# Table of the first part over 567 segments, and two chunks of 1,024 backward rows beside each flow chunk of the second loop

**Profiler page.** The page is one execution under the profiler, slowest core; times in us unless marked ns, Lnnn a source line. Parts: engine busy times, 40 slices in busy tenths (PEclk is TensorE's granted clock), DMA queues, the critical chain, the costliest instruction groups (busy, mean ns, idle before and its releaser), DMA issues. The chain is left out here.

```text
span 16836.8 us, 273584 instructions
## 1 busy us (share of the span) xinstructions
PE 10243.6 (61%) x48669; PEld 7826.2 (46%) x48669; DVE 8772.0 (52%) x25769; ACT 3241.0 (19%) x9736; POOL 12055.9 (72%) x12770
## 2 busy tenths in 40 slices
PE   4555555554555545545566666666666777777779
PEld 3444444444444444444444444444444555555558
DVE  5555555556555555555544443344444555555557
ACT  1222222222000000000222222222222222222221
POOL 6777777774777777777277777777777777777770
PEclk6666666666555555555588888888888999999999
DMA  2111111113111111111111111111112333333334
GB/s 42 16 16 16 16 15 15 15 15 73 15 15 15 15 15 15 15 15 15 20 42 43 43 43 43 43 43 43 43 43 46 70 69 69 69 69 69 69 68 130
DMA packets 1865979, 653.60 MB, mean 39 GB/s; under 512 B 1596040, under 2 KB 1696568, under 8 KB 1865146
## 3 DMA queue, kind: packets, MB, share of 16 engines
q0 software_dynamic: 401952, 415.22, 11.2%
q1 hardware_dynamic: 1462072, 236.31, 8.9%
q10 hardware_dynamic: 1922, 1.72, 0.1%
HBM read 535.75 MB, written 149.80 MB: 41 GB/s over the span
## 5 line engine op out<-in xcount | busy, mean ns | idle before, releaser
L1069 PE MATMUL conv_agg<-conv_wx,conv_hot 128*128 128x193 f32 (+1 forms) x12544 | 3980.1, 493 | 3935.9 <-DVE conv_wx L993 3935.9
L1069 PEld LDWEIGHTS conv_agg<-conv_wx,conv_hot 128*128 128x128 f32 x12544 | 3299.5, 310 | 4616.2 <-DVE conv_wx L993 3480.2
L1443 POOL DMA_INDIRECT backward_rows<-flow_bwd,flow_idx x3136 | 3078.9, 982 | 959.2 <-issue 956.1
L959 POOL DMA_INDIRECT conv_rows<-h_rows,conv_srci x3136 | 2959.3, 944 | 1047.3 <-issue 920.9
L1454 POOL DMA_INDIRECT flow_qp<-qp_rows,flow_srci x3136 | 2999.8, 957 | 963.2 <-issue 799.8
L959 POOL DMA_INDIRECT conv_rows<-in_x,conv_srci x3136 | 2963.0, 945 | 993.5 <-issue 940.3
L1652 PE MATMUL flow_hid_p<-flow_qp,ident 128*128 128x512 f32 x1568 | 1071.0, 771 | 1553.9 <-DMA flow_qp<-qp_rows,flow_srci 1552.3
L985 DVE TENSOR_TENSOR Z<-Z,conv_agg 64x193 f32 (+1 forms) x1568 | 518.2, 330 | 2846.1 <-PE conv_agg L1069 2841.3
L1584 ACT ACTIVATE flow_hot_t<-flow_hot_p 128x512 f32<-128x512 f32 x784 | 468.2, 597 | 6055.6 <-PE flow_hot_p L1635 6047.9
L993 DVE TENSOR_TENSOR conv_wx<-conv_rows,conv_wgt_p 128x768 f32<-128x768 f32 (+1 forms) x1568 | 1392.5, 888 | 459.8 <-DMA conv_rows<-h_rows,conv_srci 338.6
L1041 ACT ACTIVATE conv_wgt_p<-conv_logw 128x24 f32<-128x24 f32 (+1 forms) x1568 | 301.5, 192 | 6378.2 <-DVE conv_logw L1020 6378.2
(11 more groups left out here) (319 smaller groups left out, 14548.3 us busy)
## 6 DMA issues: line engine op xcount, KB each, us to landing
Z<-backward_rows SPq DMA_DIRECT2D x334, 264.0 KB, 2.8
bwd_rows<-backward_rows SPq DMA_DIRECT2D x196, 264.0 KB
conv_rows<-in_x,conv_srci POOLq DMA_INDIRECT x3136, 2.4
conv_rows<-h_rows,conv_srci POOLq DMA_INDIRECT x3136, 2.4
flow_qp<-qp_rows,flow_srci POOLq DMA_INDIRECT x3136
backward_rows<-flow_bwd,flow_idx POOLq DMA_INDIRECT x3136
conv_srci<-edges_src SPq DMA_DIRECT2D x1568, 2.0 KB
conv_dsti<-edges_dst SPq DMA_DIRECT2D x1568, 2.0 KB
```

The lines of the kernel that those rows point to most:

```text
L959: pool.indirect_dma_start(out=rows[u][:, j, :], out_offset=None, in_=table[:, :], in_offset=bass.IndirectOffsetOnAxis(ap=srci[u][:, j:j + ...
L1069: last = nc.tensor.matmul(agg[u][:, 0:W], hot[u][:, j, :], wx[u][:, j, :], start=(j == 0), stop=(j == T - 1))
L1443: pool.indirect_dma_start(out=bwd_dram[:, :], out_offset=bass.IndirectOffsetOnAxis(ap=idx[u][:, j:j + 1].bitcast(U32), axis=0), in_=bwd[u] ...
```

**Old kernel.**

| what | value |
|---|---|
| median of 3 runs | 16838.04 us (16837.26 to 16844.57) |
| the profiled execution | 16838.54 us, span 16836.8 us |
| PE (matmul) busy | 10243.6 us, 61% |
| PEld (weight load) busy | 7826.2 us, 46% |
| DVE busy | 8772.0 us, 52% |
| ACT busy | 3241.0 us, 19% |
| POOL busy | 12055.9 us, 72% |

**Task.**

```python
src = jax.random.randint(jax.random.fold_in(_gk, 2), (400000,), 0, 12500, jnp.int32)
dst = jax.random.randint(jax.random.fold_in(_gk, 3), (400000,), 0, 12500, jnp.int32)
_o = jnp.argsort(dst, stable=True)
src = src[_o]
dst = dst[_o]
...
past, future = (edge_index[0], edge_index[1])
x_p = x[past]
x_f = x[future]
flow_fwd = jnp.concatenate([x_f, x_p, edge_attr], axis=1)
flow_bwd = jnp.concatenate([x_p, x_f, edge_attr], axis=1)
flow_total_in = jnp.concatenate([flow_fwd, flow_bwd], axis=0)
flow_processed = _mlp(flow_total_in, Wf1, bf1, Wf2, bf2)
dest = jnp.concatenate([future, past], axis=0)
flow_total = jax.ops.segment_sum(flow_processed, dest, num_segments=x.shape[0])
return _mlp(flow_total, Wn1, bn1, Wn2, bn2)
```

**Change tried.**

`EARLY_ROWS` goes from 64 to 81, so the first part's table covers 567 segments (290,304 edges) and the second's covers 109,696 edges. About 214 flow chunks are then left for the second loop, and each takes two table chunks instead of one: two loads of 1,024 rows, two key additions, two one-hots, two groups of eight matmuls and two additions to F. There are four row buffers instead of two; the one-hot buffers stay two, but one for each half of a flow chunk rather than one for each flow chunk. The table of source counts is laid out over 96 + 32 partitions, and the tables' capacity goes from 512 to 640 entries.

```diff
-EARLY_ROWS = 64
+EARLY_ROWS = 81
+TALLY_ROWS = 96
 EARLY_SEGS = SQ * EARLY_ROWS
 EA1 = EARLY_SEGS * CH
 EB = E - EA1
-EARLY_EP, LATE_EP = EA1 // EARLY_ROWS, EB // EARLY_ROWS
+EARLY_EP, LATE_EP = EA1 // TALLY_ROWS, EB // (P - TALLY_ROWS)
...
-        NCT, NCS = table_chunks(CH), table_chunks(CHS)
+        NCT, NCS = table_chunks(CH), shared_chunks()
...
+        clo = [own.enter_context(nc.sbuf_tensor(f"{tag}_clo{n}", [P, TS], FP32)) for n in range(4)]
+        chot = two("chot", [P, TS, P])
...
+                for h in range(2):
+                    off = sp.value_load(crow_off[0:1, bass.ds(4 * c + 2 * u + h, 1)], min_val=0, max_val=EA1)
+                    sp.dma_start(crows[2 * u + h].rearrange("p t w -> p (t w)"),
+                                 bwd_dram[bass.ds(off, CHS), :].rearrange("(p t) w -> p (t w)", t=TS)).then_inc(cloaded[u], 16)
...
-                nc.vector.tensor_tensor(f, f, sum_p[u][0:FW, P:2 * P], ALU.add).then_inc(cadded[u], 1)
+                for h in range(2):
+                    b = dve.value_load(crow_blk[0:1, bass.ds(4 * c + 2 * u + h, 1)], min_val=0, max_val=NB)
+                    if h:
+                        dve.wait_ge(cadded[u], 2 * c + 1)
+                    f = F[:, bass.ds(b * P, P)]
+                    nc.vector.tensor_tensor(f, f, sum_p[u][0:FW, (h + 1) * P:(h + 2) * P], ALU.add).then_inc(cadded[u], 1)
...
-                    nc.vector.tensor_scalar(clo[u][:, :], crows[u][:, :, BW - 1], cless_first[:, bass.ds(2 * c + u, 1)],
-                                            None, ALU.add).then_inc(clo_ready[u], 1)
+                    dve.wait_ge(cloaded[u], (c + 1) * 32)
+                    for h in range(2):
+                        nc.vector.tensor_scalar(clo[2 * u + h][:, :], crows[2 * u + h][:, :, BW - 1],
+                                                cless_first[:, bass.ds(4 * c + 2 * u + h, 1)], None, ALU.add).then_inc(clo_ready[u], 1)
...
-                    dve.wait_ge(clo_ready[u], c + 1)
-                    if started(c):
-                        dve.wait_ge(csum_done[u], c)
-                    nc.vector.tensor_tensor(chot[u], cols_p[:, P:2 * P].unsqueeze(1).to_broadcast([P, TS, P]),
-                                            clo[u][:, :].unsqueeze(2).to_broadcast([P, TS, P]), ALU.is_equal).then_inc(chot_ready[u], 1)
+                    dve.wait_ge(clo_ready[u], 2 * c + 2)
+                    for h in range(2):
+                        nc.vector.tensor_tensor(chot[h][:, :, :], cols_p[:, P:2 * P].unsqueeze(1).to_broadcast([P, TS, P]),
+                                                clo[2 * u + h][:, :].unsqueeze(2).to_broadcast([P, TS, P]), ALU.is_equal).then_inc(chot_ready[u], 1)
...
             def early_sums(c, u, i):
-                pe.wait_ge(chot_ready[u], c + 1)
                 pe.wait_ge(added[u], 2 * i)
-                for j in range(TS):
-                    last = nc.tensor.matmul(sum_p[u][0:FW, P:2 * P], crows[u][:, j, 0:FW], chot[u][:, j, :], start=(j == 0), stop=(j == TS - 1))
+                for h in range(2):
+                    pe.wait_ge(chot_ready[u], 2 * c + 1 + h)
+                    for j in range(TS):
+                        last = nc.tensor.matmul(sum_p[u][0:FW, (h + 1) * P:(h + 2) * P], crows[2 * u + h][:, j, 0:FW],
+                                                chot[h][:, j, :], start=(j == 0), stop=(j == TS - 1))
                 last.then_inc(csum_done[u], 1)
```

More of the change, by code:

```diff
@@ L54, in table_chunks, with shared_chunks @@
     return -(-most_chunks(ch) // P) * P
+def shared_chunks():
+    return -(-4 * MAX_SHARED // P) * P
 SEGS = -(-E // CH)
@@ L161, in build @@
         shared_at = spare_z + 6 * NCS
[L162 to L165, removed]
+        shared_rows = [Z[:, shared_at + u * TS * BW:shared_at + (u + 1) * TS * BW].rearrange("p (t w) -> p t w", t=TS) for u in range(4)]
+        shared_at += 4 * TS * BW
         jump = Z[:, shared_at:shared_at + NB1]
@@ L217, in build @@
         flow(nc, go, "flow", s_src, s_dst, s_ea16, qp_dram, bwd_dram, Z, F, wt, ident, col, col2, ones, ones_b,
-             lower_b, upper_b, first[1], jump, ea16_copied, (off_s, blk_s, less_first_s, shared_rows, shared_hot), *by_target)
+             lower_b, upper_b, first[1], jump, ea16_copied, (off_s, blk_s, less_first_s, shared_rows), *by_target)
         backward_sums(nc, go, "bwd", bwd_dram, F, col, off_s[:, NCS:2 * NCS], blk_s[:, NCS:2 * NCS], less_first_s[:, NCS:2 * NCS], loops)
@@ L528, in block_tables @@
 def block_tables(nc, tag, below, begin, jump, col, ones, tab_i, tab_f, row_off, row_blk, to_row, loops, wt, wh, bias_h, wn2_h, ident):
-    ch, CQ = CHS, table_chunks(CHS) // P
+    ch, CQ = CHS, shared_chunks() // P
     with ExitStack() as own:
@@ L564, in _ @@
             link = chained(dve, vec)
-            nc.vector.tensor_scalar(below[:, 0:NB1], below[:, 0:NB1], float(EARLY_EP), 0.5, ALU.add, ALU.mult).then_inc(halved, 1)
+            nc.vector.tensor_scalar(below[:, 0:NB1], below[:, 0:NB1], float(LATE_EP), 0.5, ALU.add, ALU.mult).then_inc(halved, 1)
             nc.vector.memset(wh[:, :], 0.0).then_inc(blank, 1)
@@ L609, in _ @@
             pe.wait_ge(halved, 1)
-            nc.tensor.matmul(total_p[:, 0:NB1], ones[0:EARLY_ROWS, :], below[0:EARLY_ROWS, 0:NB1], start=True, stop=True)
-            nc.tensor.matmul(late_p[:, 0:NB1], ones[EARLY_ROWS:P, :], below[EARLY_ROWS:P, 0:NB1],
+            nc.tensor.matmul(total_p[:, 0:NB1], ones[0:TALLY_ROWS, :], below[0:TALLY_ROWS, 0:NB1], start=True, stop=True)
+            nc.tensor.matmul(late_p[:, 0:NB1], ones[TALLY_ROWS:P, :], below[TALLY_ROWS:P, 0:NB1],
                              start=True, stop=True).then_inc(totals, 1)
@@ L912, in gmm_sums @@
             space, thr, diff = tally
-            src_f, junk = space[:, 0:EARLY_EP], space[:, EARLY_EP:2 * EARLY_EP]
-            src_i = space[:, 2 * EARLY_EP:3 * EARLY_EP].bitcast(I32)
+            src_f, junk = space[:, 0:LATE_EP], space[:, LATE_EP:2 * LATE_EP]
+            src_i = space[:, 2 * LATE_EP:3 * LATE_EP].bitcast(I32)
         block = own.enter_context(nc.Block())
@@ L973, in _ @@
             if tally is not None:
-                nc.vector.memset(src_f[EARLY_ROWS:P, LATE_EP:EARLY_EP], float(PAD)).then_inc(late_end, 1)
+                nc.vector.memset(src_f[0:TALLY_ROWS, EARLY_EP:LATE_EP], float(PAD)).then_inc(late_end, 1)
             def add(i, u):
@@ L1047, in _ @@
                 act.wait_ge(copies[1], COPIES * 16)
-                act.dma_start(src_i[0:EARLY_ROWS, :], s_src[0:EA1].rearrange("(p t) -> p t", t=EARLY_EP)).then_inc(src_in, 16)
-                act.dma_start(src_i[EARLY_ROWS:P, 0:LATE_EP], s_src[EA1:E].rearrange("(p t) -> p t", t=LATE_EP)).then_inc(src_in, 16)
+                act.dma_start(src_i[0:TALLY_ROWS, 0:EARLY_EP], s_src[0:EA1].rearrange("(p t) -> p t", t=EARLY_EP)).then_inc(src_in, 16)
+                act.dma_start(src_i[TALLY_ROWS:P, :], s_src[EA1:E].rearrange("(p t) -> p t", t=LATE_EP)).then_inc(src_in, 16)
                 turns(act, TALLY_AFTER, exponent, bufs=BUFS)
                 act.wait_ge(src_in, 32)
-                nc.scalar.activation(src_f[0:EARLY_ROWS, :], src_i[0:EARLY_ROWS, :], ACT.Copy).then_inc(floated, 1)
-                nc.scalar.activation(src_f[EARLY_ROWS:P, 0:LATE_EP], src_i[EARLY_ROWS:P, 0:LATE_EP], ACT.Copy).then_inc(floated, 1)
+                nc.scalar.activation(src_f[0:TALLY_ROWS, 0:EARLY_EP], src_i[0:TALLY_ROWS, 0:EARLY_EP], ACT.Copy).then_inc(floated, 1)
+                nc.scalar.activation(src_f[TALLY_ROWS:P, :], src_i[TALLY_ROWS:P, :], ACT.Copy).then_inc(floated, 1)
                 act.wait_ge(late_end, 1)
@@ L1389, in flow @@
         vec, init, spare_ready = sem("vec"), sem("init"), sem("spare_ready")
-        crow_off, crow_blk, cless_first, crows, chot = shared
-        clo = two("clo", [P, TS])
+        crow_off, crow_blk, cless_first, crows = shared
+        clo = [own.enter_context(nc.sbuf_tensor(f"{tag}_clo{n}", [P, TS], FP32)) for n in range(4)]
+        chot = two("chot", [P, TS, P])
         cloaded, clo_ready, chot_ready, csum_done, cadded = (sem2(n) for n in (
@@ L1414, in load_sums @@
             def load_sums(c, u):
-                off = sp.value_load(crow_off[0:1, bass.ds(2 * c + u, 1)], min_val=0, max_val=EA1)
                 if started(c):
@@ L1418, in load_sums @@
                     plain(sp, go)
-                sp.dma_start(crows[u].rearrange("p t w -> p (t w)"),
-                             bwd_dram[bass.ds(off, CHS), :].rearrange("(p t) w -> p (t w)", t=TS)).then_inc(cloaded[u], 16)
+                for h in range(2):
+                    off = sp.value_load(crow_off[0:1, bass.ds(4 * c + 2 * u + h, 1)], min_val=0, max_val=EA1)
+                    sp.dma_start(crows[2 * u + h].rearrange("p t w -> p (t w)"),
+                                 bwd_dram[bass.ds(off, CHS), :].rearrange("(p t) w -> p (t w)", t=TS)).then_inc(cloaded[u], 16)
             def early_sent(pairs):
@@ L1487, in add @@
                 if c is not None:
```

(16 more changed lines are left out.)

**Effect.** New time over old: 1.0156, so slower.

The changed kernel takes 17103.99 us (median, 17097.95 to 17122.46) against 16841.31 us for the kernel before in the same series: ratio 1.0156, 95% interval 1.0138 to 1.0173. It is slower by some 260 us. The forecast was slower, 16905 us, with 17040 us as the upper end of its range.

What follows compares the result with a forecast made beforehand. GpSimd's transfers pace both flow loops at 10.2 us a chunk; added work fills VectorE and TensorE, making about 214 chunks 10.5 us. 16838 + 64 + 3 (larger tables) = 16905 us, range 16832 to 17040.

Steps and rivals of the forecast that it cites:

- The tail gains nothing: Tail after the flow loops: stays at 196 chunks, 345 us, since 1,741 or 1,119 edges a block both need two chunks.
- GpSimd sets 10.2 us before: Both flow loops: GpSimd's indirect transfers, eight a chunk, take 10.2 us, so moving table sums between flow chunks gains nothing.
- VectorE and TensorE are filled to the period: Second flow loop: added work of 2.0 us on VectorE and 1.93 on TensorE meets slack of 2.0 and 1.4 us.
- 10.5 us a flow chunk, 0.3 x 214 = 64 us: About 214 flow chunks of the second loop: 10.5 us each in place of 10.2, adding 64 us.
- the chain from sums through addition, one-hots and rank product to the next sums: Flow chunks with added work: VectorE and TensorE depend on each other in this order; no separate size given.
- 0.28 us and 0.3 us before it: VectorE's second addition per flow chunk: 0.28 us plus 0.3 us before it, within 2.0 us of added work.
- TensorE's clock rises from 0.94: Flow chunks with added work: clock may rise with less idling; if that and overlap hide all added work, 16841 us.
- The tables' 3 us: Larger tables: some 3 us, paid once.

**Why the prediction was wrong.**

**Main cause.** The change gives each flow chunk of the second loop two table chunks. VectorE waits for TensorE's table sums, reads the block number of each addition from a table, adds both, and makes the next one-hots after that. No long instruction of VectorE covers these two register reads. They lie in VectorE's own sequence, and also, with 1.4 us a turn, in a ring between two engines: TensorE's table sums, two additions, two one-hots, VectorE's rank product, TensorE's rank completion and hidden products, the next table sums. One turn of that ring takes 10.8 to 10.9 us at TensorE's full clock. In 61 of 172 turns the hidden products ran, in whole or in part, at the lower level of the clock, and the turn took 12.5 us. That is 11.44 us on average, where GpSimd needs 10.19, and over 213 steps it is 266 us; the tail starts 267 us later.

The proof is an order of instructions. With the one-hots made first and the additions after them, same work and same buffers, the kernel took 16856.3 us, ratio 1.0002 to the kernel before. With four one-hot buffers and the changed kernel's order it took 17118.9 us, ratio 1.0160. The one-hots lie in the ring in either order. What the new order takes out is the time of the reads, which then run while the one-hots do: from the start of the sums to the first instruction behind the wait 3.69 us instead of 4.54, and from there to the rank product 2.90 instead of 3.42.

**The tail gains nothing: right.** The prediction said that a smaller second table saves no chunk, as a block's rows fall from 1,741 to 1,119 and both need two chunks of 1,024. The tail has 196 chunks in 345 us before and after.

**GpSimd sets 10.2 us before, so moving sums within the loop gains nothing: right.** With only one table chunk beside each flow chunk, the second's rows left out, the kernel of 567 segments took 16843.2 us, ratio 0.9996.

**VectorE and TensorE are filled to the period: near the truth as load, and the smaller part of the cost.** With all the added work, the kernel that makes its one-hots before the additions ran at 10.2 us a chunk. TensorE had 341 of 400 us busy there, VectorE 280. In the changed kernel's order VectorE's own sequence is some 10.4 us, so that the work and the exposed reads together do not quite fit.

**The step that failed: 10.5 us a flow chunk, 0.3 x 214 = 64 us.** It was 11.44 us, 266 us, four times as much; slower was right, its size was not. The prediction named the chain from sums through addition, one-hots and rank product to the next sums, but it did not add it up; it added each engine's new work to that engine's slack. Added up from the changed kernel's timeline: 4.54 us from the start of the sums to the first addition, 0.95 to the second, 0.2 to the one-hots, 2.27 until the rank product starts, 0.61 until TensorE starts to complete the ranks, 2.24 until the next sums start: 10.81 us.

**Under-priced in it: the register reads.** For the second addition the prediction set 0.28 us and 0.3 us before it. Between the additions it was 0.67 us, and the first addition's block number, which the kernel before reads ahead of its wait, is now read behind it, 0.85 us more. Of these 1.5 us of reading, 1.4 left the ring when the order was turned (10.8 us to an estimated 9.4). Putting both reads before the wait, and nothing else, gave 16989.5 us, ratio 1.0068; in 23 of 37 chunks about 1 us of reading was still exposed there, after a one-hot of only 0.69 us. Made behind the two table one-hots of 2.3 us, the reads cost nothing. Where TensorE was relieved (seven of eight second matmuls left out) the kernel still took 16936.6 us, 10.57 us a chunk, of which VectorE waited 0.14 for TensorE. So the estimate of 10.5 was near what VectorE's sequence alone makes of it; what it lacks is the ring and the slow turns.

**The clock: it did not rise.** The prediction held it possible that TensorE's clock rises from 0.94 as it idles less. From 15200 to 15600 us it was 0.96 before the change and 0.95 after it. TensorE lost its wait for the gather and got a new idle time of 0.9 us a chunk before the rank completion, beside the 1.1 us for ScalarE. In 61 of 172 turns the hidden products were slow: in one such turn they took 2.04 and 1.74 us instead of 1.09 and 1.05, after the same two idle times (1.21 and 0.90 us) as in a turn at full clock (1.21 and 0.89). Why the clock falls in some turns and not in others stays open. These turns cost 0.59 x 213 = 126 us, nearly half of the added time, and the sum had no term for them. With the one-hots made before the additions the same stretch has a clock of 1.00. The Trainium skill, "TensorE: Matmul & The Clock Gate" (What's actually happening), describes such a clock as having only two states, released by activity; the 1.09 and 2.04 us of the same pair of instructions agree with two levels.

**The tables' 3 us: a miss without weight.** The prediction added some 3 us for larger tables, which no run shows. The flow stage starts 0.9 us later (first source copy at 8426.4 us before, 8427.3 after).

**What to carry to other kernels.**

Before doubling the work beside a loop that another engine paces, add up the ring, not the engines: from one engine's result through the other engine's next instructions back to the first, with the time from a result to the wait's end and every register read behind the wait. Put behind a cross-engine wait only what needs it, and let reads of addresses run behind a long instruction. The Trainium skill, "Perfetto Trace Analysis" (Optimization Strategies), advises to work on the engines that block the critical path when the matmul engine idles for others; here that was right in direction, but VectorE needed an order, not less work.

**What the runs showed of the hardware that was not expected.**

- A register read by VectorE's sequencer cost nothing while the table one-hots of 2.3 us ran, and 0.65 to 0.85 us when it stood alone, between two additions or behind a wait. Two additions took 0.70 us as a pair after the one-hots, 1.23 us when the read fell between them. Behind a one-hot of 0.69 us two reads still showed 1.0 us.
- A fall of the clock is paid in full in a ring: the turns at full clock were 10.81 and 10.91 us, the one at a granted clock of 0.86 took 12.46 us, and its hidden products account for the difference (3.4 us from their start to the next sums instead of 1.8). Where GpSimd's pace left room, such slow products cost nothing: in the kernel with four one-hot buffers and the one-hots made before the additions one pair took 2.04 and 1.51 us at 15312.70 and 15314.54 us, and it still ran at 10.2 us a chunk.
